# One middle order of the routing work for all groups but the first, with some work moved between the engines, in an attention and mixture-of-experts kernel

### What is the reference?

```python
x = x + tanh(g_xattn[0]) * mha(layernorm(x), ctx, ctx)       # x: 64 x 64 x 256, 16 heads of 16, causal mask -10000
x = x + tanh(g_ffn[0]) * ffn(layernorm(x))

def ffn(x):                                                  # 4096 tokens, 32 experts, top 8, inner size 96
    probs = softmax(x @ gate_w)
    w, sel = top_k(probs, 8)
    w = w / sum(w)
    # pairs (token, expert) are ordered by expert; an expert takes at most C = 2 * (T * 8 // 32) of them
    xg = x_pad[t_slot].reshape(E, C, H)
    y = einsum(silu(xg @ w_gate) * (xg @ w_up), w_down)
    return zeros.at[t_slot].add(w_slot * y)
```

### Which lines change?

All groups but the first follow one middle order: `soon` holds for every group (`HALF = NG`), and `GROUP_OF`'s late branch (`behind`) is empty. In the middle order the gate's exponential and the marks come behind the step's exponentials on ScalarE, the marks behind the values and the next scores and the places last on TensorE, and the weights behind the next mask and maximum on VectorE. Beside this: the second normalization goes from VectorE to ScalarE; the queries carry the factor Q, and the maximum is negated in its reduction; first normalizations 2 to 4 and values 0 to 3 go to GpSimd, ahead of the scatters; the maxima of the weights begin at step 12; the weight split goes in halves, and its low part reads the high one from PSUM, where TensorE puts it; in the second stage SyncE issues both loads of a pair from pair 3 on.

```diff
@@ constants
-            EARLY = 3
-            MAX_PER_STEP = {k: 2 if k % 2 else (1 if k in (14, 18, 22, 26) else 0) for k in range(9, 28)}
+            FIRST_MAX = 12
+            EARLY, HALF = 1, NG
+            ON_POOL = (2, 3, 4)
+            VALUES_ON_POOL = 4
+            MAX_PER_STEP = {k: 2 if k % 2 else 1 for k in range(FIRST_MAX, 28)}
@@ TensorE
+                    def keep(i):
+                        pe.wait_ge(hi_made, i + 1)
+                        rows, dst = stage_shape(i), split_dst(i, 0)
+                        for c in range(2):
+                            wait(pe, lo_done, 2 * i - 1 + c)
+                            nc.tensor.matmul(split_keep(i, c), identh[0:rows, 0:rows], half_of(i, dst, c),
+                                             start=True, stop=True).then_inc(hi_done, 1)
...
-                        early = g is not None and g < EARLY
-                        behind = late if late is not None and late >= EARLY else None
-                        if early:
+                        soon = g is not None and g < HALF
+                        behind = late if late is not None and late >= HALF else None
+                        if soon:
                             turn_x(g)
                         if has(k - 1):
                             turn_exp(k - 1, 1)
-                        if early:
+                        if soon:
                             gate(g)
                         if has(k - 1):
                             values(k - 1)
-                        if early:
+                        if g == 0:
                             turn_marks(g)
                         if has(k + 1):
                             scores(k + 1)
-                        if early:
+                        if g == 0:
                             places(g)
+                        elif soon:
+                            turn_marks(g)
...
                         if has(k + 2):
                             turn_qk(k + 2)
...
+                        if soon and g > 0:
+                            places(g)
...
+                        for i in split_pieces(k):
+                            keep(i)
@@ ScalarE
-                        nc.scalar.activation(qT[:, :, :], turn[:, 0:KT, :], ACT.Copy).then_inc(q_done, 1)
+                        nc.scalar.activation(qT[:, :, :], turn[:, 0:KT, :], ACT.Copy, scale=Q).then_inc(q_done, 1)
...
+                    def second_norm(g):
+                        act.wait_ge(rstd2_made, g + 1)
+                        wait(act, xt2_done, g)
+                        wait(act, xl_done, 2 * g)
+                        for t in range(2):
+                            nc.scalar.activation(xn2[t][:, :], xs[:, 2 * g + t, :], ACT.Identity, bias=nmr2[:, t:t + 1],
+                                                 scale=rstd2[:, t:t + 1]).then_inc(xn2_done, 1)
...
+                        if soon:
+                            second_norm(g)
                         if has(k - 1):
                             turned_exp(k - 1, 0)
-                        if early:
+                        if soon:
                             features(g)
                         if has(k - 1):
                             turned_exp(k - 1, 1)
...
-                        if early:
-                            high(2 * g)
-                            high(2 * g + 1)
+                        if g == 0:
+                            high(0)
+                            high(1)
+                            gate_exps(0)
+                            marks(0)
+                        if has(k):
+                            exps(k)
+                        if soon and g > 0:
                             gate_exps(g)
                             marks(g)
-                        if has(k):
-                            exps(k)
...
-                        if has(k):
+                        if k >= VALUES_ON_POOL and has(k):
                             spread_values(k)
                         if has(k + 2) and k != 1:
                             queries(k + 2)
                             keys(k + 2)
...
-                        if g is not None and not early:
+                        if g:
                             high(2 * g)
                             high(2 * g + 1)
-                        if has(k + 3) and k != 1:
+                        if has(k + 3) and k + 3 not in ON_POOL:
                             norm(k + 3)
@@ VectorE
-                        nc.vector.tensor_reduce(smax[:, :], sc[b][:, :, :], AX.X, ALU.max).then_inc(max_done, 1)
-                        dve.wait_ge(max_done, j + 1)
-                        nc.vector.tensor_scalar(nmax[b][:, :], smax[:, :], -Q, None, ALU.mult).then_inc(nmax_done, 1)
+                        nc.vector.tensor_reduce(nmax[b][:, :], sc[b][:, :, :], AX.X, ALU.max, negate=True).then_inc(nmax_done, 1)
...
-                            nc.vector.tensor_scalar(xn2[t][:, :], xs[:, j, :], mv2[:, t, 0:1], rstd2[:, t:t + 1],
-                                                    ALU.subtract, ALU.mult).then_inc(xn2_done, 1)
+                        nc.vector.scalar_tensor_tensor(nmr2[:, :], mv2[:, :, 0], -1.0, rstd2[:, :], ALU.mult, ALU.mult
+                                                       ).then_inc(rstd2_made, 1)
...
-                        if early:
-                            low(2 * g)
-                            low(2 * g + 1)
-                            weigh(g)
+                        if g == 0:
+                            low(0)
+                            low(1)
+                            weigh(0)
                         if has(k + 1):
                             mask_max(k + 1)
+                        if soon and g > 0:
+                            weigh(g)
...
-                        if g is not None and not early:
+                        if g:
                             low(2 * g)
                             low(2 * g + 1)
@@ GpSimd, ahead of the scatters
+                    def norm(j):
+                        pool.wait_ge(rstd_made, sum(1 for a, _ in LOADS if a <= j))
+                        wait(pool, tqk_done, j - 1)
+                        nc.gpsimd.tensor_scalar(xn[j % 2][:, :], xs[:, j, :], rstd[:, j:j + 1], nmr[:, j:j + 1],
+                                                ALU.mult, ALU.add).then_inc(xn_done, 1)
+                        pool.wait_ge(xn_done, j + 1)
+
+                    def spread_values(j):
+                        pool.wait_ge(cdup_in[j], 32)
+                        wait(pool, pv_done, j)
...
+                    spread_values(0)
+                    norm(2)
+                    norm(3)
+                    spread_values(1)
+                    norm(4)
+                    spread_values(2)
+                    spread_values(3)
                     for j in range(NT):
                         scatter(j)
@@ second stage, SyncE and ScalarE
-                        for t in range(2 if q >= RX else 1):
+                        for t in range(2 if q >= 3 else 1):
...
-                    for q in range(RX):
+                    for q in range(3):
```

More of the change, by code:

```diff
@@ L147, in build @@
             vpair = sbuf(phase, "vpair", [P, 2, HEADS // 2, 2, HD + 1], F32)
-            smax = sbuf(phase, "smax", [P, HEADS], F32)
+            nmr2 = sbuf(phase, "nmr2", [P, 2], F32)
             nmax = [sbuf(phase, f"nmax{i}", [P, HEADS], F32) for i in range(2)]
@@ L198, in build @@
             mkT_ps = r_ps[0:E, 6 * E:6 * E + P].bitcast(BF16)
+            hi_ps = s_ps[:, 2:4, :]
             wT_ps = turn[0:3, 0, :]
@@ L213, in build @@
             stat1, stat1_chain, stat2, stat2_chain = (sem(n) for n in ("stat1", "stat1_chain", "stat2", "stat2_chain"))
-            xn_done, tqk_done, q_done, k_done, s_done, sc_done, max_done, nmax_done = (sem(n) for n in (
-                "xn_done", "tqk_done", "q_done", "k_done", "s_done", "sc_done", "max_done", "nmax_done"))
+            xn_done, tqk_done, q_done, k_done, s_done, sc_done, rstd2_made, nmax_done = (sem(n) for n in (
+                "xn_done", "tqk_done", "q_done", "k_done", "s_done", "sc_done", "rstd2_made", "nmax_done"))
             exp_done, tp_done, pT_done, v_done, pv_done, rden_done, att_done, x1_done = (sem(n) for n in (
@@ L221, in build @@
                 "pick_step", "ex_done", "mkT_done", "mkT_copied", "place_done", "weigh_step", "routed"))
-            wmax_step, wmax_done, wmax_turned, wmax_top, wmax_shared, scale_step, hi_done, lo_done = (sem(n) for n in (
-                "wmax_step", "wmax_done", "wmax_turned", "wmax_top", "wmax_shared", "scale_step", "hi_done", "lo_done"))
+            wmax_step, wmax_done, wmax_turned, wmax_top, wmax_shared, scale_step, hi_made, hi_done, lo_done = (sem(n) for n in (
+                "wmax_step", "wmax_done", "wmax_turned", "wmax_top", "wmax_shared", "scale_step", "hi_made", "hi_done", "lo_done"))
             n_done, s0_done, sums_done, list_step = (sem(n) for n in ("n_done", "s0_done", "sums_done", "list_step"))
```

(101 more changed lines are left out.)

### What does the profiler show before the change?

One profiled execution on the slowest core, in us unless ns is written; L12 is line 12 of the kernel. 1 busy time (PEld: TensorE's weight loads), 2 busy tenths in 40 slices (PEclk: granted clock), 3 DMA queues, 4 the chain that ended last, 5 costly groups with the idle time before them and its releaser, 6 DMA issues.

```text
span 893.4 us, 27012 instructions
## 1 busy us (share of the span) xinstructions
PE 686.0 (77%) x7390; PEld 547.4 (61%) x7390; DVE 710.2 (79%) x2212; ACT 568.2 (64%) x1469; POOL 544.5 (61%) x586
## 2 busy tenths in 40 slices
PE   3876777786777724208999999999999999937776
PEld 2655666665666623006778787887877787725554
DVE  7777899999999848755888888888888888827776
ACT  5878987887788835355777777777777777710000
POOL 3067747777777767862777777677777777740000
PEclk9998555555555555557999999999999999969999
DMA  9645658876563376875777777777777777649997
GB/s 226 188 163 183 201 172 242 266 234 225 194 219 138 123 225 196 223 214 169 215 221 224 219 216 229 219 225 225 222 227 216 216 228 225 187 191 412 421 422 311
DMA packets 137741, 202.62 MB, mean 227 GB/s; under 512 B 50560, under 2 KB 114048, under 8 KB 133504
## 3 DMA queue, kind: packets, MB, share of 16 engines
q1 hardware_dynamic: 106016, 118.15, 45.0%
q0 software_dynamic: 26112, 77.63, 23.5%
q10 hardware_dynamic: 5472, 5.13, 1.7%
HBM read 114.07 MB, written 86.77 MB: 225 GB/s over the span
## 4 chain that ended last, share of the span: by engine, by line
PE 40%; DMA 8%; issue 3%; DVE 2%; POOL 1%; ACTq 1%; ACT 0%; DVEq 0%; SPq 0%; POOLq 0%
PE gu_ps L1102 18%; PE y_ps L1123 9%; DMA yl<-ytab 8%; PE xT_ps L1091 7%; PE hT_ps L1113 3%; PE y_ps L1149 2%; POOL ytab L1275 1%; ACTq L1181 0%; ACT hb L1171 0%; DVE yb L1237 0%; DVE hf L1222 0%; ACTq L1182 0%; DMA ytab<-yb,ids 0%; DVE yv L1257 0%; DVE xT L1204 0%
## 5 line engine op out<-in xcount | busy, mean ns | idle before, releaser
L1275 POOL DMA_INDIRECT ytab<-yb,ids x288 | 278.0, 965 | 116.5 <-issue 86.2
L1021 POOL DMA_INDIRECT xg<-xrow,slots x256 | 257.9, 1007 | 129.6 <-issue 72.5
L1102 PE MATMUL gu_ps<-wgu,xT 128*128 x1728 | 192.7, 249 | 9.6 <-issue 2.0
L1102 PEld LDWEIGHTS gu_ps<-wgu,xT 128*128 128x128 f16 x1728 | 129.1, 97 | 70.1 <-issue 47.8
L556 ACT ACTIVATE pr<-sc,nmax 128x64 f32<-128x64 f32 x512 | 125.3, 338 | 0.9 <-DVE nmax L695 0.9
L1123 PE MATMUL y_ps<-wdn,hT 96*128 x864 | 118.1, 272 | 0.1
L1091 PE MATMUL xT_ps<-identh,xt 128*128 128x128 f16 x1152 | 89.1, 221 | 35.2 <-DMA xt<-xg 35.2
L1171 ACT ACTIVATE hb<-hf,wfac 128x192 f16<-128x192 f32 x144 | 65.5, 455 | 70.0 <-DVE hf L1222 70.0
L1222 DVE SCALAR_TENSOR_TENSOR hf<-gu_ps,xt,sg 128x96 f32<-128x96 f32 x288 | 83.3, 314 | 21.3 <-issue 20.7
L1237 DVE COPY yb<-y_ps 128x512 f32<-128x512 f32 x144 | 98.5, 684 | 0.8 <-PE y_ps L1123 0.8
L1091 PEld LDWEIGHTS xT_ps<-identh,xt 128*128 128x128 f16 x1152 | 75.3, 99 | 36.1 <-DMA xt<-xg 36.1
(11 more groups left out here) (181 smaller groups left out, 1073.9 us busy)
## 6 DMA issues: line engine op xcount, KB each, us to landing
xt<-xg SPq DMA_DIRECT2D x282, 152.0 KB
yl<-ytab SPq DMA_DIRECT2D x32, 1024.0 KB, 9.1
cdup<-in_ctx_dram SPq DMA_DIRECT2D x64, 128.0 KB, 3.6
stage<-in_L_ffn_w_gate_dram SPq DMA_DIRECT2D x16, 384.0 KB, 5.3
stage<-in_L_ffn_w_up_dram SPq DMA_DIRECT2D x16, 384.0 KB, 4.4
stage<-in_L_ffn_w_down_dram SPq DMA_DIRECT2D x16, 384.0 KB, 4.9
xg<-zrow SPq DMA_DIRECT2D x32, 152.0 KB
ytab<-yb,ids POOLq DMA_INDIRECT x288
```

The lines of the kernel that those rows point to most:

```text
L1021: nc.gpsimd.indirect_dma_start(xg, bass.IndirectOffsetOnAxis(ap=slots[b][:, j % 2, c:c + 1], axis=0), xrow[:, j % XR, :], None).then_inc(s ...
L1102: last = nc.tensor.matmul(gu_ps[b][:, t * GU:(t + 1) * GU], xT[b][:, t, src + half, :], wgu[:, part, half, bass.ds(at, GU)], start=(i == 0 ...
L1275: nc.gpsimd.indirect_dma_start(ytab_all, bass.IndirectOffsetOnAxis(ap=ids[q % RI][:, t:t + 1], axis=0), yb[r][:, t, :], None).then_inc(yb_ ...
```

### What were the times without the change?

| what | before |
|---|---|
| median of three | 895.27 us (893.53 to 895.71) |
| the profiled execution's own time | 895.25 us |
| its span | 893.4 us |
| TensorE, VectorE, ScalarE, GpSimd busy | 77%, 79%, 64%, 61% |
| scatters of the first stage, first and last start | 48.4 and 396.6 us |

### What was expected?

The prediction took GpSimd's chain of scatters to set the end of the first stage. From 895.3 us it took 12 for the scatters' waits and 2 for the second stage's loads, giving 881 us, range 872 to 894.

### Faster or slower?

New time over old: 0.9924, so faster.

The changed kernel takes 887.84 us (median of ten, 884.77 to 888.94), beside 895.0 for the kernel before (ten runs, 890.81 to 895.71). The ratio is 0.9924, with a 95% interval of 0.9909 to 0.9940: faster by 7.2 us. The forecast was 14 us.

A forecast was written before the change was run, and what follows sets the result against it.

The forecast's parts named there:

- three loads fewer ahead of ScalarE's first copy: Second stage: ScalarE issues three loads in place of six ahead of its first copy, which comes some 2 us earlier.
- The step that failed: End of the first stage: GpSimd's scatter chain sets it, and the keep on TensorE and split halves are off the chain.
- the border's term of the sum: End of the first stage: 12 us taken away as GpSimd's scatters wait less for slots.
- The copy's sign: First stage: the keep on TensorE, its copy of the high halves, is not on the chain; no time counted for it.
- The scatters' term: First stage: of GpSimd's 15.1 us of waits for slots, 12 us go with one middle order.
- the middle order removes the starvation: First stage: one middle order from the second group on has no early-to-late step, where GpSimd's largest wait was 9.65 us.
- a group keeps within GpSimd's 20.2 us: First stage: with the middle order a group should take less than GpSimd's 20.2 us, as in the late order, 19.4 us.
- The other side: First stage: groups need 21.5 us, GpSimd starves 20 us in all, giving 901 us; slower by over 0.3% had chance 0.16.

### Why the direction was right and the size half

**The main cause.** The changed kernel is 7.2 us faster mainly because GpSimd's scatters no longer starve, with some 2 us from three loads fewer ahead of ScalarE's first copy in the second stage. It is not 14 us faster because the split of the experts' weights into high and low halves then holds the end of the first stage. In the profiles the scatters end 22.7 us earlier (397.57 to 374.90 us) and the split 1.3 us (395.47 to 394.16); the second stage's first load follows the later of the two and moves by 5.15 us, from 400.56 to 395.41. With the low halves of the weights and TensorE's copies for them left out of the changed kernel that load came at 383.65 and the time fell from 887.84 to 876.06 us, 11.8 for 11.8.

**The step that failed.** The forecast said that the scatter chain sets the end of the first stage and that TensorE's copy of the high halves and the split in halves are not on the chain. That was true of the kernel before by 2.1 us only: its last low half ended at 395.47, its last scatter at 397.57. With the landing of the scatters' data, for which the stage's end waits too, it was 3.8 us: GpSimd went on at 399.70, and with the split as the last end it would have been about 395.9. So of twelve microseconds taken off the scatters, no more than 3.8 could reach the border unless the split moved as well, and the border's term of the sum, 12 us, measured 5.15. The timeline before showed both ends; only the one that came last was read.

**The copy's sign.** TensorE's copy of the high halves into PSUM was taken to be free; it was on the chain and cost time. With the low halves reading SBUF as before, and all else changed, the kernel took 883.07 us, 4.8 less, of which 3.9 lay at the border. The 16 pieces of the split behind the lists took 25.5 us in place of 26.1. The larger part is at the start: TensorE no longer had copies ahead of the last attention step's transposes, which came at 328.45 in place of 332.42, and the low halves behind the lists began 3.3 us earlier.

**The scatters' term.** Twelve microseconds were forecast and 22.7 measured. The 15.1 us of waiting for slots went altogether, waits for the rows rose by some 3 us, the start came 1.0 earlier (47.37 us), and 9.8 us came from the scatters themselves (257.9 to 248.1 us busy), which the forecast had left in place. With the copy taken out of the changed kernel they were back at 256.1, so 8.0 of the 9.8 belong to scatters stretched beside VectorE's low halves while these read two operands from SBUF: 5.39 us for one in the kernel before, 0.96 for each one beside the same work in the changed kernel, where one operand comes from PSUM, and 6.13 for one with that operand back in SBUF. The Trainium skill, page "SBUF — State Buffer", section "Who interferes with whom", states that a VectorE instruction with two SBUF inputs contends with a GpSimd instruction that reads SBUF; the traces agree, with these numbers.

**What was right.** That the middle order removes the starvation: put alone into the kernel before, it left no wait for slots but the first, and the time fell from 893.77 to 890.88 us, with the split again the last to end (394.48 us, first load at 395.88, where the changed kernel has 395.41). That a group keeps within GpSimd's 20.2 us: slots came in time throughout. That three loads fewer ahead of ScalarE's first copy are worth 2 us: with six of them back the changed kernel took 890.01 us, 2.2 more. So the sum is 5 us at the border and 2 in the second stage in place of 12 and 2; 887.84 lies within the range given, 872 to 894, because the range reached nearly up to the old time, not because the border had been read rightly.

**The other side.** The feared case, groups of 21.5 us and scatters that starve, did not come with the middle order. It came with the late order from group 3 on in the changed kernel: 22.2 us for a group, 909.87 us in all. There ScalarE, which now does the second normalization, stood 3.9 us in a group for VectorE's statistics. So the late order, which took 19.4 us for a group in the kernel before, no longer fits the changed kernel; that the moved normalization alone makes the difference is read from this wait and not shown by a run.

**Open.** What the move of the normalization, the fused maximum and the later start of the weights' maxima are worth by themselves was not tried.

### What carries over to other kernels?

Before a saving on the chain that ends a stage is priced, find the end of every other thing that the next stage waits for; the gain ends at the second latest. A copy that spares one engine a conflict can still cost time through the engine that makes it, if that engine takes its work in order and the copy waits there ahead of later work. When an operation moves to another engine, the place at which that engine waits for its operands moves too, and an order of work that suited the old place may not suit the new one.

### What was not expected of the hardware?

With the copy taken out, ten low-half instructions back to back on VectorE (5.36 us, two SBUF operands each) held one scatter of GpSimd for 6.13 us, the whole run of instructions and not one of them; so they did in the kernel before (5.39 us) and in the kernel before with the middle order alone (5.37 us). Single pairs of the same instructions, with pauses of 0.7 us between them, left the next scatters at 0.96 to 0.97 us. But a run of eight of them at the same pace, earlier in the stage of the kernel with the order alone (4.33 us), stretched the scatters beside it to 1.29 us at most. What sets the two runs apart stays open.
